# A vision-transformer tower in one launch: the loop over image pairs written out, a gate product and an expert pair in other slots, a division in another form

## The diff under test

Three things change. Each engine's stream is written out for all 132 rounds, without the loop. The gate product and what follows it move to later groups, and so does one expert pair with its neighbours, while some mixes move one group earlier. The division at the end of attention (a product with the reciprocal) is written with three operands instead of two.

```diff
-PE_AT = dict(t2=0, t3=2, total=5, t1=7, top=10, router=18, qk=(12, 16), out=(22, 29), h=31, scores=(34, 39, 42, 45),
-             sums=(53, 54, 55, 56), experts=(20, 25, 30, 35, 40, 46, 51, 56), prep=(12, 22, 34))
-ACT_AT = dict(ct2=2, xt=5, ct1=11, router=23, elu=(14, 19), gate=(25, 31), e=26, scores=(38, 41, 45, 49))
-DVE_AT = dict(copy=2, keep=9, pmax=6, negm=16, router1=22, router2=24, elu=(18, 24), gated=(29, 34), h1=36,
-              aggregate=42, y=61, mix=(26, 27, 31, 32, 35, 36, 40, 41, 46, 47, 51, 52, 56, 57, 62, 63), prep=(8, 16,
+PE_AT = dict(t2=0, t3=2, total=5, t1=7, top=10, router=18, qk=(12, 16), out=(24, 30), h=32, scores=(35, 39, 42, 45),
+             sums=(53, 54, 55, 56), experts=(20, 25, 31, 36, 41, 46, 51, 56), prep=(12, 22, 34))
+ACT_AT = dict(ct2=2, xt=5, ct1=11, router=23, elu=(14, 19), gate=(27, 32), e=26, scores=(38, 41, 45, 49))
+DVE_AT = dict(copy=2, keep=9, pmax=6, negm=16, router1=22, router2=24, elu=(18, 24), gated=(30, 35), h1=37,
+              aggregate=42, y=61, mix=(26, 27, 30, 31, 36, 37, 41, 42, 46, 47, 51, 52, 56, 57, 61, 62), prep=(8, 16,
               28, 40))
...
-        dve.tensor_tensor(out, num[:, :, :, 0:4], rden[:, :, :].unsqueeze(3).to_broadcast([SC, 2, HEADS, 4]),
-                          ALU.mult).then_inc(sm["y_ready"], 1)
+        dve.scalar_tensor_tensor(out=out, in0=num[:, :, :, 0:4], scalar=1.0,
+                                 in1=rden[:, :, :].unsqueeze(3).to_broadcast([SC, 2, HEADS, 4]),
+                                 op0=ALU.mult, op1=ALU.mult).then_inc(sm["y_ready"], 1)
...
-            head = min(6, B)
-            for r in range(head):
+            for r in range(B + 4):
                 at(r)
-            if B - 2 > head:
-                with eng.Fori(head // 2, B // 2 - 1) as i:
-                    for par in range(2):
-                        one_round(eng, i, par, None, [True] * 5, True, True)
-            for r in range(max(head, B - 2), B + 4):
-                at(r)
```

## What the kernel has to compute

```python
# tokenizer
logits = conv(img, conv_w) + conv_b                      # 196 x 128 x 128
masks = one_hot(argmax(logits, axis=1))
score = einsum('bschw,c->bshw', img[:, None] * masks[:, :, None], score_w)
attn = softmax(score.reshape(B, S, -1), axis=-1)         # over all pixels
feats = einsum('bschw,bshw->bsc', masked, attn) @ embed_w + embed_b
h = feats * present
# attention, on the layer norm of h
q, k = elu(x @ Wq) + 1, elu(x @ Wk) + 1                  # 4 heads of 64
num, den = running sums over tokens of q k v and q k
h = h + (num / max(den, 1e-6)) @ Wo * sigmoid(x @ Wg)
# experts, on the layer norm of h
top 2 of softmax(x @ router_w.T + router_b), weights made to sum to 1
h = h + sum over the two of weight * (x @ expert_w.T + expert_b)
```

## Where the time went without the edit

| measure | value |
| --- | --- |
| time, median of three runs | 7172.44 us (7172.21 to 7187.85) |
| the profiled execution's own time | 7170.85 us |
| its span | 7169.1 us |
| mean granted TensorE clock, share of full speed | 0.979 |
| instructions | 206618 |
| PE busy | 6495.8 us (91%) |
| DVE busy | 6009.1 us (84%) |
| ACT busy | 5518.0 us (77%) |
| POOL busy | 2946.2 us (41%) |

### Its profile

The page is one execution under the profiler, slowest core; times in us unless marked ns, Lnnn a source line. Parts: engine busy times, 40 slices in busy tenths (PEclk is TensorE's granted clock), DMA queues, the critical chain, the costliest instruction groups (busy, mean ns, idle before and its releaser), DMA issues.

```text
span 7169.1 us, 206618 instructions
## 1 busy us (share of the span) xinstructions
PE 6495.8 (91%) x62762; PEld 5245.6 (73%) x62762; DVE 6009.1 (84%) x14883; ACT 5518.0 (77%) x16385; POOL 2946.2 (41%) x5791
## 2 busy tenths in 40 slices
PE   6999999999999999999999999999999999999997
PEld 4777777777777777777777777777777777777775
DVE  7888888888888888888888888888888888888885
ACT  5887777777777877777778777777777777777773
POOL 4444444434443444344444444444444444434441
PEclk9999999999999999999999999999999999999999
DMA  4333233323332333233323332333233323333330
GB/s 104 81 85 86 75 78 86 84 75 80 83 86 76 79 86 83 76 80 84 84 76 81 86 81 76 83 83 83 76 82 87 79 76 85 84 80 78 82 87 7
DMA packets 394751, 573.69 MB, mean 80 GB/s; under 512 B 261027, under 2 KB 338202, under 8 KB 338203
## 3 DMA queue, kind: packets, MB, share of 16 engines
q1 hardware_dynamic: 393499, 558.28, 29.8%
HBM read 487.62 MB, written 70.40 MB: 78 GB/s over the span
## 4 chain that ended last, share of the span: by engine, by line
PE 50%; DVE 17%; ACT 16%; issue 14%; DVEq 1%; SPq 0%; ACTq 0%; POOL 0%; DMA 0%; POOLq 0%
ACT onehot L452 15%; PE psum L961 12%; PE psum L323 12%; DVE negmx L404 10%; PE psum L324 9%; PE psum L335 7%; PE psum L796 3%; DVE onehot L408 1%; PE psum L814 1%; PE psum L813 1%; DVE h L869 1%; ACT expx L778 1%; DVE qk L783 1%; PE psum L812 1%; PE psum L797 1%
## 5 line engine op out<-in xcount | busy, mean ns | idle before, releaser
L452 ACT ACTIVATE onehot<-psum,negmx 128x196 bf16<-128x196 f32 x14592 | 5122.3, 464 | 1261.6 <-DVE negmx L404 1175.9
L404 DVE TENSOR_REDUCE negmx<-psum 128x2 f32<-128x392 f32 (+1 forms) x8320 | 4325.3, 552 | 774.7 <-PE psum L324 757.4
L323 PE MATMUL psum<-wA,patches 128*128 128x196 bf16 x16384 | 3387.0, 262 | 430.9 <-ACT onehot L452 384.6
L324 PE MATMUL psum<-wB,patches 128*128 128x196 bf16 x16384 | 3228.8, 252 | 0.0
L323 PEld LDWEIGHTS psum<-wA,patches 128*128 128x128 bf16 x16384 | 2502.7, 153 | 876.1 <-ACT onehot L452 598.4
L324 PEld LDWEIGHTS psum<-wB,patches 128*128 128x128 bf16 x16384 | 2564.2, 157 | 171.4 <-issue 169.9
L961 PE MATMUL psum<-wff,xT 128*98 128x384 f32 x4096 | 1527.3, 496 | 81.9 <-DVE mixb L979 74.1
L986 POOL TENSOR_TENSOR outb<-mixa,mixb 98x192 f32<-98x192 f32 x256 | 201.7, 788 | 2360.0 <-DVE mixb L979 2354.1
L961 PEld LDWEIGHTS psum<-wff,xT 128*98 128x98 f32 x4096 | 597.3, 166 | 462.4 <-issue 327.9
L335 PE MATMUL psum<-onehot,fs 128*32 128x196 bf16 x16384 | 793.3, 300 | 0.8 <-ACT onehot L452 0.8
L335 PEld LDWEIGHTS psum<-onehot,fs 128*32 128x32 bf16 x16384 | 600.8, 225 | 124.3 <-ACT onehot L452 1.3
(11 more groups left out here) (165 smaller groups left out, 6048.7 us busy)
## 6 DMA issues: line engine op xcount, KB each, us to landing
patches<-planes_pad SPq DMA_DIRECT2D x4608, 97.5 KB
planes_pad<-xs SPq DMA_DIRECT2D x128, 292.5 KB, 5.1
xin<-in_x SPq DMA_DIRECT2D x128, 192.0 KB, 2.5
out<-outb SPq DMA_DIRECT2D x128, 147.0 KB
planes_pad<-xs SPq DMA_DIRECT2D x128, 97.5 KB, 5.5
wff<-in_expert_wT SPq DMA_DIRECT2D x2, 576.0 KB
wqk<-in_Wq SPq DMA_DIRECT2D x1, 192.0 KB
wqk<-in_Wk SPq DMA_DIRECT2D x1, 192.0 KB
```

The lines of the kernel that those rows point to most:

```text
L323: pe.matmul(out, tap_rows[par][:, :, w], wA[:, :], start=True, stop=False, skip_group_check=True)
L324: mm = pe.matmul(out, tap_rows[par][:, :, w], wB[:, :], start=False, stop=True, skip_group_check=True)
L404: dve.tensor_reduce(negmx[:, k % RING, 0:m], src, AX.X, ALU.max, negate=True).then_inc(max_ready, 1)
L452: hot = act.activation(onehot[:, k % RING, t], logits[k % SLOTS][:, t * S:(t + 1) * S], ACT.Exp, bias=negmx[:, k % RING, t:t + 1])
```

## Forecast, written ahead of the run

TensorE was taken to nearly set the pace, idle only 3.3 us in an image inside the loop's body. 7172 - 182 (loop) - 60 (moved slots), division about zero, gave 6,930 us, between 6,850 and 6,998 us.

## Measured

New time over old: 0.9600, so faster.

The kernel after takes 6889.22 us (median of 4 runs, 6882.28 to 6898.16), the kernel before beside it 7173.89 us. The ratio is 0.9600 with a 95% interval of 0.9581 to 0.9618: 287 us less.

What follows compares the result with a forecast made beforehand.

Steps and rivals of the forecast that it cites:

- largest term, the loop: At the loop's back edge: each crossing costs 3.0 us that nothing hides; 60 trips make about 182 us, giving 6,990 us.
- the term of the moved slots: Inside each image: gate and expert products wait less; at best 186 us over 124 images, a third counted, about 60 us.
- The prediction's pair: Two images in the loop, 109.4 us: the one crossing the back edge 56.2 us, the other 53.2 us.
- head of straight code: Unrolled images before the loop: one takes 53.1 us, so images without a crossing cost the same in and out of it.
- the loop's waits against registers: Inside the loop's images: these waits were claimed to cost nothing visible.
- a second source: At the expert products, which wait 0.5 us for a mix: mixes moved one group earlier were claimed to help.
- The division: End of attention: its other form is one small instruction per image, away from the wait rows, worth about zero.
- The way to a slower time: Instruction fetch of straight code: stalls over 1.5 us in each of 128 images would end near 7,200 us; slower given 0.04.
- the loop's body seems to be fetched anew on each trip: Instruction queues before: read from 15.4 MB for 206,618 instructions, 75 bytes each, as an argument against the slower time.

## Afterwards

### Why the prediction was right

The prediction was 6,930 us with a range of 6,850 to 6,998 us; measured were 6889.22 us. Its direction and its mechanism were right. Its largest term, the loop, was 57 us too small, and the term of the moved slots 12 us too large.

**The main cause: the loop's back edge.** With the loop written out and nothing else changed the kernel took 6940.19 us, 0.9667 of the time before: 239 of the 287 us. At each of the 59 crossings from one trip to the next, the streams of VectorE, ScalarE and TensorE issued nothing for 2.85, 2.53 and 3.94 us on average between the branch and the next instruction. TensorE, the engine that sets the pace, went idle for 2.5 to 3.3 us, and at 58 of the 59 crossings its granted clock was then at half, the 1.2 GHz level, for several us. The image that held a crossing took 56.94 us on average, the others 53.16 us. What the streams waited for were the first instructions of a body too long to be still at hand. GpSimd's back edge took 0.27 us with 179 instructions a trip and 2.69 us with 354. The queues of instructions brought 15.42 MB for the loop and 11.08 MB for straight code. With the loop kept on TensorE alone, a transfer on its instruction queue lay between the branch and the next instruction at all 59 crossings, and that instruction came 1.4 to 1.6 us after the transfer's end. The Trainium skill, "Runtime: NRT & Kernel Launch", section "Instruction fetch mechanics", says that a taken branch to a target outside the pages that are held forces a fetch before execution can go on; these numbers agree. The Trainium skill, "Advanced Engine Details and Errata", section "Control Flow Timing", gives a compare-and-branch about 108 ns; here even the short bodies took 0.27 to 0.30 us to their next instruction, and the long ones over 2 us, and it is the measurement that counts.

**The term that was mis-sized.** I took 3.0 us for a crossing from one pair of images (3443.4 to 3552.8 us) and multiplied by 60 trips, of which 59 end in a crossing. That crossing was one of the cheapest: its image took 56.2 us, the 59 range from 55.9 to 58.1 us, and their mean is 3.77 us over the rest. The loop's term was 182 us in the prediction and is 239 us by the run, 223 us by the mean of the trace. A stretch of ten pairs would have shown it. By the granted clock, 58 of the 59 crossings have a stretch at half clock; the 43 images with a short one took 56.69 us on average, the 15 with a longer one 57.72 us. The prediction's pair held a short one, so its 3.0 us contain that price without naming it, and it had no term for the longer ones.

**What the head of straight code showed.** The prediction read the 53.1 us from 305.0 to 358.1 us as an image of straight code. The loop is entered at 346 us, within it. The image before, 251.9 to 305.0 us, lies in straight code as a whole and took 53.1 us as well, so the conclusion stood: straight code has no stall of its own. The prediction also said that the loop's waits against registers cost nothing visible. Written out, images took 53.09 us against 53.16 us between crossings in the loop, so this cost 0.07 us an image in these tables. It is not free in all tables: with the moved slots, images without a crossing took 52.96 us in the loop and 52.65 us written out.

**The moved slots.** I counted a third of the 186 us that TensorE waited for the elu results and the mixes, about 60 us. The change without the loop is worth 48 us (0.9667 of the time before with the loop written out alone, 0.9600 with all of the change), and 45 of them come with the slots of the gate product and what follows it alone (6894.03 us). I had named the earlier mixes, for which the expert products wait, as a second source. They are none that can be measured: moving the gate's slots alone cut the expert products' wait for the mixes from 76.9 to 44.5 us already. There was a reason for a discount, and it showed: the gate product's wait of 133.6 us went to nothing, and the wait of the logit products for ScalarE's one-hot rows rose from 210.1 to 260.1 us. That the discount was to a third had no working behind it, so that it came close is partly luck.

**The division.** The prediction put its other form at about zero. The instruction took 191 ns in both forms, and TensorE waited for it 0.3 us in all. It was not run by itself; the expert pair, the mixes and the division together are worth 0.0004 of the ratio, less than the measurement can tell.

**The fetch of straight code.** The way to a slower time was that straight code would have to be fetched and might stall. It is fetched, 64 bytes an instruction and 4.3 MB less than for the loop, and no image shows a stall: the longest in steady state takes 52.86 us, the mean is 52.65 us. The prediction had read from the same queues that the loop's body seems to be fetched anew on each trip. This was right, but it did not tie the cost of a crossing to it. The sum of this rival was off as well: 1.5 us in 128 images is 192 us, which on 6,930 us gives 7,120 us, and 7,200 us needs 2.1 us an image.

**What stays open.** Which engine pays: in the tables of the kernel after, the loop on TensorE alone cost 166 us, on all engines but TensorE 138 us (about 97 us of it at the crossings), on all of them 227 us. TensorE's back edge costs most, but none is the cause alone; VectorE's and ScalarE's were not kept one by one. How the 3.77 us split into stall and slow clock is an estimate and not a run: 0.8 us for the clock by TensorE's waits, 1.1 us by images with and without a slow stretch. Why the next instruction came over 1 us after the transfer's end is not shown.

### What to carry to other kernels

Before pricing a loop, read the period of every trip from an instruction that runs once per trip, over the whole trace, and list the branch and the first instruction after it on each engine: a branch that lasts, or is followed by, microseconds of nothing is the price, and it grows in visible time when the engine that sets the pace loses its clock behind it. If writing the loop out is not possible, more work per trip saves in proportion to the crossings (119 us here for half of them), while taking only one engine's stream out of the loop saves less than its stall, since the stalls of the others lie under it (TensorE's out: 227 - 138 = 89 us, 1.5 us a crossing, where its stream stands for 3.94 us). A wait that is moved out of the way of the busiest engine was worth about a third of its length here (45 of 133.6 us); most of the rest came back at the next wait (the idle time before the logit products rose from 264.0 to 330.2 us).

### What the runs showed of the hardware

- The stall behind a taken branch depends on the length of the body: GpSimd went on after 0.27 us with 179 instructions a trip and after 2.69 us with 354, SyncE after 0.30 us with 99 and with 195.
- It hardly depends on the length beyond that: on TensorE it was 3.94 us with 2,151 instructions a trip and 4.00 us with 4,299.
- With the loop on TensorE alone, an instruction transfer lay between branch and next instruction at all 59 crossings, and the instruction came 1.4 to 1.6 us after its end. By the page of the kernel before, a transfer was 16 KB on TensorE's queue (10.32 MB in 630) and 8 KB on the others' (5.10 MB in 622).
- At 58 of 59 crossings with the loop on all engines, a TensorE idle time of 2.5 to 3.3 us went with a stretch at half clock, in which logit products started 0.17 us apart and not 0.08 to 0.09 us. With the loop on all engines but TensorE the idle time was 1.2 to 1.7 us, and 16 of 59 crossings had such a stretch.
